# Gate and up adapters as three 256-column products, with factor blocks spread by SBUF transfers

### Which function is being tuned?

```python
def L1_cond(x, W_gate, W_up, W_down, A_gate, B_gate, A_up, B_up, A_down, B_down, lora_indices, layer_idx):
    B, N, H, F = (4, 128, 1024, 2752); L, R, RANK = (1, 16, 16); SCALE = 0.5
    def lora_add(base, inp, A, B):
        Ab = A[layer_idx][lora_indices]          # (batch, 16, in)
        Bb = B[layer_idx][lora_indices]          # (batch, out, 16)
        t = jnp.einsum('bri,bni->bnr', Ab, inp)
        return base + jnp.einsum('bor,bnr->bno', Bb, t) * SCALE
    gate = lora_add(jnp.einsum('bnh,fh->bnf', x, W_gate), x, A_gate, B_gate)
    up = lora_add(jnp.einsum('bnh,fh->bnf', x, W_up), x, A_up, B_up)
    act = jax.nn.silu(gate) * up
    return lora_add(jnp.einsum('bnf,hf->bnh', act, W_down), act, A_down, B_down)

def reference(...):
    x = x + L0_ffn(L0_cond(x, ...), ...)
    x = x + (L1_cond(x, ...) @ sign(weight).T + bias)
    return x
```

### What does the change do?

Each adapter product becomes three matmuls of 256 columns, over the overlapping token spans 0 to 256, 128 to 384 and 256 to 512, each adding into its columns of the same bank. For each span the four blocks of 32 rows of the factors (`lora_b[:, span]`) and of the rank vectors (`lora_t[:, n, span]`) are packed with the combinations of high and low words of the batches that the span covers. In the first part of each group and in the rest of 64 rows, the engines write the packed blocks themselves: six ScalarE copies and four VectorE subtractions a piece. In the six other parts (`nextB`) ScalarE writes one copy of 128 rows (`b_hi`) and VectorE one subtraction (`b_low`) a piece into a new buffer `b_words`, earlier in the part than before, and nine transfers within SBUF on SyncE's queue (`spread_b`) then write `lora_b`: six of high words, of 64 or 32 rows, and three of low words; a row is 3 KB. They wait for the last piece's low word and for the last up adapter of the part in hand. TensorE waits for all nine before the next part's first adapter. One of the two buffers for turned `x` now lies in `b_words`.

```diff
@@ -137,6 +137,15 @@
 T_BANK = 6
 
 
+SPANS = (slice(0, 256), slice(128, 384), slice(256, 512))
+
+HI_BLOCKS = ((0, 0, 0, 64), (2, 64, 64, 64), (0, 64, 0, 32), (1, 0, 32, 32), (1, 96, 64, 32), (2, 0, 96, 32))
+
+LO_BLOCKS = ((0, 96, 0, 0), (1, 32, 32, 0), (1, 64, 64, 2), (2, 32, 96, 2))
+
+SPREAD = len(HI_BLOCKS) + len(LO_BLOCKS) - 1
+
+
 def build_layers(nc, x, cond_index, lora_index, cond_w, W_base, b_base, enc0, enc1, coefs, masks, fourier, scratch,
                  W_gate, W_up, W_down, A_gate, B_gate, A_up, B_up, A_down, B_down, sign_w, bias, identity,
                  own_batch, out):
@@ -185,7 +194,7 @@
         lora_b = sb("lora_b", [P, 3, PT, 2, P], F32R)
 
 
-        lora_t = sb("lora_t", [P, 2, 2, G], F32R)
+        lora_t = sb("lora_t", [P, 2, len(SPANS), 256], F32R)
 
         lora_ad = sb("lora_ad", [P, PT, 4, 64], F32R)
 
@@ -220,7 +229,9 @@
         acc = sb("acc", [P, 10, G], F32)
         gated = sb("gated", [P, G], F32)
         act_f = sb("act_f", [P, G], F32)
-        x_quads = [sb("x_quads", [P, H], F32), nat_down[:].rearrange("p a b -> p (a b)")[:, 2 * H:3 * H]]
+        b_words_sb = sb("b_words", [P, 2, PT, 256], F32)
+        b_hi, b_low = (b_words_sb[:, word].bitcast(F32R) for word in range(2))
+        x_quads = [b_words_sb[:].rearrange("p s j t -> p (s j t)")[:, 0:H], nat_down[:].rearrange("p a b -> p (a b)")[:, 2 * H:3 * H]]
         own_sb = sb("own_sb", [P, GB + 4], F32)
         b_col = sb("b_col", [P, KC], F32)
         bias_col = sb("bias_col", [P, KC], F32)
@@ -255,6 +266,7 @@
         x1_psum, x1_sum, x1_hi, x1_lo = sem("x1_psum"), sem("x1_sum"), sem("x1_hi"), sem("x1_lo")
         rank_psum, rank_moved, rank_step = sem("rank_psum"), sem("rank_moved"), sem("rank_step")
         rank_words, ranks_zeroed = sem("rank_words"), sem("ranks_zeroed")
+        b_spread = sem("b_spread")
         rank_sum, rank_hi, rank_lo = sem("rank_sum"), sem("rank_hi"), sem("rank_lo")
         ranks_added, ranks_moved, ranks_whole = sem("ranks_added"), sem("ranks_moved"), sem("ranks_whole")
         rest_read, rest_psum, rest_moved = sem("rest_read"), sem("rest_psum"), sem("rest_moved")
@@ -389,7 +401,9 @@
 
             def load_x_quads(g, p):
 
-                if p == 1:
+                if p == 0:
+                    sp.wait_ge(b_spread, 16 * SPREAD * (NQ - 1) * g)
+                elif p == 1:
                     sp.wait_ge(piece_turned, piece_number(g - 1, NQ - 1, first_of("DREM", g - 1) + 2))
                 elif p >= 2:
                     sp.wait_ge(xt_turned, 4 * (g - 1) + p - 1)
@@ -428,10 +442,25 @@
                     sp.dma_start(nat_down[32 * quadrant:32 * quadrant + 32, :, 0:32], down_rest[quadrant % 2])\
                       .then_inc(nat_down_full, 16)
 
+            def spread_b(g, q):
+
+                sp.wait_ge(piece_lo, START + low_number(g, q - 1, first_of("nextB", g) + 3))
+                sp.wait_ge(up_psum, START + TILES * g + PT * q)
+                for span, to, row, rows in HI_BLOCKS:
+                    sp.dma_start(lora_b[to:to + rows, span].rearrange("p j t f -> p j (t f)").bitcast(F32),
+                                 b_words_sb[row:row + rows, 0])\
+                      .then_inc(b_spread, 16)
+                for span, to, row, rows in ((0, 96, 0, 32), (1, 32, 32, 64), (2, 32, 96, 32)):
+                    sp.dma_start(lora_b[to:to + rows, span].rearrange("p j t f -> p j (t f)").bitcast(F32),
+                                 b_words_sb[row:row + rows, 1])\
+                      .then_inc(b_spread, 16)
+
             def load_part(g, q):
                 load_sign_part(g, q)
                 for k in range(3, 6):
                     load_gate_up(g, q, NAT_GU + k, q, k)
+                    if k == 3 and not (isinstance(q, int) and q == 0):
+                        spread_b(g, q)
                 for k in range(2):
                     load_gate_up(g, q, NAT_GU + PART_UNITS + k, q + 1, k)
                 sp.wait_ge(piece_turned, piece_number(g, q, first_of("D2", g) + 2))
@@ -457,6 +486,8 @@
                 load_sign_part(g, 6)
                 for k in range(3, 6):
                     load_gate_up(g, NQ - 1, NAT_GU + k, NQ - 1, k)
+                    if k == 3:
+                        spread_b(g, NQ - 1)
                 load_down_rest(g)
                 load_sign_part(g, 7)
 
@@ -619,9 +650,14 @@
 
         HALVES = ((slice(0, P // 2), slice(0, G // 2)), (slice(P // 2, P), slice(G // 2, G)))
 
-        def rest_columns(kind):
-
-            return lora_b_rem[:, kind].rearrange("p t (n f) -> p (t n) f", n=2)[:, 0::3, :]
+        def rank_columns(row, n, column, times):
+
+            columns = lora_t[row:row + 32, n].rearrange("p s t -> p (s t)")[:, column:column + P * times]
+            return columns.rearrange("p (i t) -> p i t", i=times)
+
+        def rest_columns(span):
+
+            return lora_b_rem[:, span].rearrange("p t (n f) -> p (t n) f", n=2)[:, 0::3, :]
 
         def rank_bank_pair(j):
             return ps[:, RANK_BANKS + j, 0:256].rearrange("p (s t) -> p s t", s=2)
@@ -677,12 +713,11 @@
                 act.wait_ge(piece_turned, piece_number(g, q, c) + 1)
                 act.activation(dst, src, func).then_inc(piece_hi, 1)
 
-            def doubled(g, q, c, dsts, src):
+            def spread(g, q, c, spans, src):
 
                 act.wait_ge(piece_turned, piece_number(g, q, c) + 1)
-                for dst, (rows, _) in zip(dsts, HALVES):
-                    for to, _ in HALVES:
-                        last = copy(dst[to], src[rows])
+                for span, to, row, rows in HI_BLOCKS:
+                    last = copy(spans[span][to:to + rows], src[row:row + rows])
                 last.then_inc(piece_hi, 1)
 
             def unit(g, q, name, m):
@@ -708,8 +743,12 @@
                 act.wait_ge(up_psum, START + TILES * g + PT * part)
                 for j in js:
                     c = b_piece(g, name, j)
-                    doubled(g, q, c, [lora_b[:, kind, j].rearrange("p t f -> p (t f)") for kind in range(2)],
-                            bank_of(c)[:, 0:256])
+                    spread(g, q, c, [lora_b[:, span, j].rearrange("p t f -> p (t f)") for span in range(3)],
+                           bank_of(c)[:, 0:256])
+
+            def b_words(g, q, j):
+                c = first_of("nextB", g) + j
+                piece(g, q, c, b_hi[:, j], bank_of(c)[:, 0:256])
 
             def mixing(g, e):
                 p, kh = e // 2, e % 2
@@ -742,10 +781,11 @@
                 act.wait_ge(ranks_zeroed, 3)
                 act.wait_ge(up_psum, START + TILES * g)
                 for n in range(2):
-                    for j in range(4):
-                        tokens = slice(P * j, P * j + P)
-                        last = copy(lora_t[32 * j:32 * j + 32, n, :, tokens],
-                                    act_f[32 * n:32 * n + 32, tokens].unsqueeze(1).to_broadcast([32, 2, P]))
+                    for row, column, times, j in ((0, 0, 1, 0), (32, 128, 2, 1), (64, 384, 2, 2), (96, 640, 1, 3),
+                                                  (96, 0, 1, 0), (32, 640, 1, 3)):
+                        src = act_f[32 * n:32 * n + 32, P * j:P * j + P]
+                        last = copy(rank_columns(row, n, column, times),
+                                    src.unsqueeze(1).to_broadcast([32, times, P]))
                 last.then_inc(rank_hi, 2)
 
             def down_ranks(g):
@@ -823,9 +863,12 @@
                     return
                 unit(g, q, "nextG0", SPLIT_GU + 6)
                 gate_tile(g, q, 2)
+                sign_unit(g, q, "Sq", q)
+                act.wait_ge(up_psum, START + TILES * g + PT * q + 1)
+                for j in range(2):
+                    b_words(g, q, j)
                 act_tile(g, q, 2)
-                sign_unit(g, q, "Sq", q)
-                lora_b_tiles(g, q, "nextB", q + 1)
+                b_words(g, q, 2)
                 unit(g, q, "nextU0", SPLIT_GU + 7)
                 unit(g, q, "nextG1", SPLIT_GU + 8)
 
@@ -929,8 +972,8 @@
                         act.wait_ge(w_stored[v], 16)
                     ranks(g)
                 c = first_of("BREM", g)
-                doubled(g, 0, c, [rest_columns(kind) for kind in range(2)],
-                        bank_of(c)[:, 0:P].rearrange("p (t f) -> p t f", t=2))
+                spread(g, 0, c, [rest_columns(span) for span in range(3)],
+                       bank_of(c)[:, 0:P].rearrange("p (t f) -> p t f", t=2))
 
             def group(g, last):
                 act.wait_ge(x1_psum, 8 * g + KC)
@@ -1007,11 +1050,12 @@
                 dve.wait_ge(piece_hi, piece_number(g, q, c) + 1)
                 lo(dst, src, hi).then_inc(piece_lo, 1)
 
-            def doubled_low(g, q, c, kinds, src):
+            def spread_low(g, q, c, spans, src):
 
                 dve.wait_ge(piece_hi, piece_number(g, q, c) + 1)
-                for kind, (rows, _) in enumerate(HALVES):
```

(49 more changed lines are left out.)

### Where does the old version spend its time?

One profiled execution on the slowest core, in us unless ns is written; L12 is line 12 of the kernel. 1 busy time (PEld: TensorE's weight loads), 2 busy tenths in 40 slices (PEclk: granted clock), 3 DMA queues, 4 the chain that ended last, 5 costly groups with the idle time before them and its releaser, 6 DMA issues.

```text
span 1912.0 us, 31027 instructions
## 1 busy us (share of the span) xinstructions
PE 1894.1 (99%) x8912; PEld 1587.8 (83%) x8912; DVE 1473.4 (77%) x2471; ACT 754.2 (39%) x1417; POOL 541.9 (28%) x935
## 2 busy tenths in 40 slices
PE   7999999999999999999999999999999999999999
PEld 6888888888888888888888888888888888888887
DVE  6987777777778777777777877777887778777786
ACT  4453433344344444333434333434334433334431
POOL 3652122214324221221523322222061322222100
PEclk9999999999999999999999999999999999999999
DMA  9875544544576555443657555555355655556412
GB/s 235 182 144 108 107 100 99 109 95 127 151 140 128 122 101 115 99 99 71 157 138 140 122 120 111 111 107 105 69 157 138 121 121 123 111 111 122 96 41 44
DMA packets 329652, 224.65 MB, mean 117 GB/s; under 512 B 182120, under 2 KB 320232, under 8 KB 329568
## 3 DMA queue, kind: packets, MB, share of 16 engines
q1 hardware_dynamic: 289920, 194.72, 46.8%
q0 software_dynamic: 36352, 24.19, 6.9%
q10 hardware_dynamic: 3296, 4.72, 0.7%
HBM read 210.64 MB, written 12.58 MB: 117 GB/s over the span
## 4 chain that ended last, share of the span: by engine, by line
PE 97%; DVE 1%; DMA 1%; issue 1%; SPq 0%; POOLq 0%; ACT 0%; DVEq 0%; POOL 0%
PE ps L1623 28%; PE ps L1625 28%; PE ps L1624 28%; PE ps L1843 4%; PE ps L1689 2%; PE ps L1690 2%; PE ps L1770 2%; PE ps L1643 1%; PE ps L1708 1%; DMA nat_down<-x 0%; PE ps L1653 0%; DMA nat_c<-L_cond_weights 0%; PE ps L1887 0%; PE ps L1874 0%; DVE hidden L990 0%
## 5 line engine op out<-in xcount | busy, mean ns | idle before, releaser
L1623 PE MATMUL ps<-x,split 128*128 128x512 f32 x1376 | 537.5, 391 | 0.3 <-DVE split L990 0.3
L1625 PE MATMUL ps<-x,split 128*128 128x512 f32 x1376 | 536.3, 390 | 0.0
L1624 PE MATMUL ps<-x,split 128*128 128x512 f32 x1376 | 535.4, 389 | 0.0
L678 ACT ACTIVATE split<-ps 128x512 fp32r<-128x512 f32 x344 | 203.1, 599 | 432.3 <-DVE ps L1004 429.3
L570 POOL DMA_DIRECT2D nat_ad<-L_cond_A_down x224 | 136.9, 618 | 747.8 <-DVE ps L1004 738.5
L1625 PEld LDWEIGHTS ps<-x,split 128*128 128x128 f32 x1376 | 258.3, 188 | 55.8
L1624 PEld LDWEIGHTS ps<-x,split 128*128 128x128 f32 x1376 | 258.4, 188 | 54.9
L1623 PEld LDWEIGHTS ps<-x,split 128*128 128x128 f32 x1376 | 259.0, 188 | 48.1 <-DVE split L990 0.5
L1623 PE MATMUL ps<-hidden 128*128 128x512 f32 x672 | 261.5, 389 | 0.0
L1624 PE MATMUL ps<-hidden 128*128 128x512 f32 x672 | 261.5, 389 | 0.0
L1625 PE MATMUL ps<-hidden 128*128 128x512 f32 x672 | 261.4, 389 | 0.0
(11 more groups left out here) (145 smaller groups left out, 2652.9 us busy)
## 6 DMA issues: line engine op xcount, KB each, us to landing
nat<-L_cond_W_gate SPq DMA_DIRECT2D x336, 128.0 KB
nat<-L_cond_W_up SPq DMA_DIRECT2D x336, 128.0 KB
nat_down<-L_cond_W_down SPq DMA_DIRECT2D x112, 384.0 KB, 6.4
nat_a<-L_ffn_weight SPq DMA_DIRECT2D x128, 128.0 KB, 4.6
nat<-effective_weight SPq DMA_DIRECT2D x24, 512.0 KB
nat<-x SPq DMA_DIRECT2D x16, 512.0 KB
nat_b<-L_cond_B_gate POOLq DMA_DIRECT2D x224, 24.0 KB, 2.3
nat_b<-L_cond_B_up POOLq DMA_DIRECT2D x224, 24.0 KB, 2.4
```

The costliest lines, as they stand in the source:

```text
L678: act.activation(dst, src, func).then_inc(piece_hi, 1)
L1623: pe.matmul(dst, a[0], b[0], start=first, stop=False)
L1624: pe.matmul(dst, a[0], b[1], start=False, stop=False)
L1625: return pe.matmul(dst, a[1], b[0], start=False, stop=last)
```

### How long did it take before?

| | before |
|---|---|
| time, median of 3 | 1914.21 us (1912.9 to 1915.78) |
| profiled execution, its own time | 1913.66 us |
| span in the profile | 1912.0 us |
| PE busy (TensorE matmuls) | 1894.1 us, 99% |
| PEld busy (TensorE weight loads) | 1587.8 us, 83% |
| DVE busy (VectorE) | 1473.4 us, 77% |
| ACT busy (ScalarE) | 754.2 us, 39% |
| granted TensorE clock | 9 in all 40 slices (90% or more) |
| hardware DMA queue q1 | 289920 packets, 194.72 MB, 46.8% of 16 engines |
| chain that ended last | PE 97%, DVE 1%, DMA 1%, issue 1% |

### What happened to the run time?

Faster: a run takes 0.62% less time than it did.

| | before | after |
|---|---|---|
| time, median of 6 each | 1914.86 us | 1902.53 us (1901.02 to 1904.9) |
| ratio, with its 95% interval | | 0.9938 (0.9925 to 0.9951) |
| span in the profile | 1912.0 us | 1900.6 us |

What follows compares the result with a forecast made beforehand. TensorE, busy for 99% of the span, was taken to bound the kernel. Of 20.2 us or 15 us from narrower adapter products, 19 was taken, with nothing counted for VectorE and ScalarE: 1895 us, between 1890 and 1902.

Steps and rivals of the forecast that it cites:

- The gain of the products: On TensorE, each of 176 adapter products takes 0.115 us less, 20.2 us in all; 19 us was taken.
- another row: A run of 256-column matmuls elsewhere, at 0.125 us each, by which the 176 products would gain 15 us.
- The heads of the groups: VectorE and ScalarE gain a little work there; both have idle time, so nothing was counted.
- The transfers: Nine a part, 1.18 MB, awaited by TensorE: landing in 14 us of the 23 available, 9 us to spare.
- The rival of the forecast: Nine transfers behind weight loads land 3 us late in each of 24 parts: 72 us, 1967 us; slower had 0.08.

### Why the forecast of 1895 us fell short

**The main cause.** The narrower products gave what was forecast, and about a third of it was lost again in the head of the first token group (group 0), the stretch in which its first factor blocks and rank vectors are written. There the change makes ScalarE copy six blocks a factor piece instead of four, VectorE subtract four instead of two, and ScalarE write the rank vectors in twelve copies instead of eight. TensorE waits on that chain four times between 94 and 131 us. With the old counts put back in that head alone the kernel took 1895.82 us, 19.5 less than the kernel before on the same chip; the changed kernel took 1902.53, 12.3 less than the kernel before beside it. With the extra work put alone into the old kernel it took 1919.79 us against 1915.33.

**The gain of the products: right.** The forecast read 0.115 us a product from the distance of starts in the old trace, or 20.2 us for 176, and took 19, as another row gave 15. The two traces give 0.466 against 0.353 us a product, 20.0 us. Reading the distance and not the duration mattered: a matmul of 256 columns has a duration of 0.28 us and one of 512 has 0.40, but in a run they add 0.115 and 0.23.

**The heads of the groups: the step that failed.** The forecast said that VectorE and ScalarE gain a little work in the heads of the groups, that both have idle time, and counted nothing. The idle time was the mean over the span, 23% for VectorE and 61% for ScalarE. In group 0's head ScalarE ran from 83 to 92 us in the old trace without a gap, VectorE nearly so, and TensorE reached the factors of the rest (the group's last 64 hidden rows) 1.4 us after they were ready. The change put 2.7 us more on ScalarE and 2.3 us more on VectorE ahead of that point. TensorE lost 5.8 us there by the two profiles, where the forecast had nothing, and 6.7 us by the medians with and without the extra counts. In the heads of the other three groups the same extra work cost nothing, as TensorE waits only 0.2 us between 140 and 1890 us. There the pieces are written long before they are needed: in the second group ScalarE copies the factors from 515 to 555 us, and TensorE uses them from 566 on.

**Why fewer rows did not help.** Six copies of 64 or 32 rows write the same 256 rows a piece as four of 64 did, and four subtractions of 32 rows the same 128 as two of 64. But a copy from PSUM of 256 columns took 0.38 us at either height, and a subtraction 0.42 us. For such a copy the Trainium skill, "VectorE: DVE Perf Modes", in its section on the TRN2 errata, has a table that goes by the elements per row: for ScalarE 172 cycles and, with no speed-up by a faster mode, one more for each, at 1.2 GHz. An estimate by it is 428 / 1.2 = 357 ns. The trace agrees to 6%.

**The transfers: right that they cost nothing, wrong in size.** The forecast had 14 us from the last up adapter to the landing and 9 us to spare. The trace leaves 3.0 to 7.0 us. The last low word was ready 2.9 us (median) after the last up adapter, as estimated, but the issues began only 4.6 us after it (3.4 to 7.2), as weight loads stand ahead of them on the queue; the nine took 5.8 us instead of 5, and landing took 7.8 us after issue instead of 6 (medians). Without the nine transfers the kernel took 1902.77 us, no less than with them. The rival of the forecast, a landing 3 us too late in each of 24 parts and 1967 us, did not happen, but was nearer than thought. The Trainium skill, "DMA: Bandwidth & Descriptors", in its section on the anatomy of one DMA, gives for a single transfer issued by GpSimd about 2.0 us and the bytes at 436 GB/s; for 96 KB that is an estimate of 2.2 us. The trace has far more for these, which SyncE issues in a row behind other loads: 6.3 us was the shortest.

**Left over.** About 1 us more went at the ends of the groups, where TensorE now arrives 0.1 to 0.3 us too early; this is read from the traces, and no run tried it. How the 5.8 us divide between ScalarE and VectorE is only roughly settled: with ScalarE's counts alone put back the kernel took 1900.4 us, 2.1 less than the changed kernel, and by the profiles 2.2 us come back with ScalarE's counts and 3.6 more with VectorE's.

### What carries over to other kernels?

Where one engine sets the time, columns taken off its path give back what the distance of starts says, not the duration: here 0.113 us a product, against 0.115 read from the old trace. Extra work on the other engines must be checked in every place that it is added, above all in the heads, before the pipeline is filled: the slack there is the time between "ready" and "reached" in the timeline, not the idle share of the page. Splitting a copy into blocks of fewer rows cost a whole copy for each block here. The transfers, with 3 us or more to spare, spread the blocks of the inner parts at no cost; in a head without slack the blocks should stay tall.

### What was not expected of the hardware?

In the profile of the changed kernel without its nine transfers the granted clock of TensorE fell after two of the stops. Windows of that profile (busy us of PE, PEld, DVE, ACT and POOL with counts; granted clock; DMA share; GB/s):

```profile
96.00:98.00 2.00, 0.63 (x4) 0.43 (x4) 1.50 (x5) 0.88 (x3) 1.28 (x2) 1.00 0.00 0
98.00:100.00 2.00, 0.90 (x8) 0.69 (x6) 1.86 (x4) 0.83 (x2) 0.28 (x1) 1.00 0.64 116
100.00:104.00 4.00, 3.70 (x10) 2.88 (x11) 2.69 (x7) 3.75 (x10) 0.00 (x0) 0.59 0.38 110
104.00:106.00 2.00, 2.00 (x10) 1.66 (x9) 1.92 (x4) 0.60 (x1) 0.00 (x0) 0.97 0.10 26
```

TensorE had been busy for 1.53 of the 4 us before. From 100 to 104 us the mean granted clock was 0.59, most of it at the lower level, 1.2 GHz; matmuls of 512 columns started 0.43 us apart instead of 0.23, and between 100.64 and 104.28 us nine distances took 3.64 us instead of 2.05. In the profile of the changed kernel the same stops came without this fall.

Yet the fall cost nothing in the end. VectorE and ScalarE went on meanwhile, so that the stop of 1.0 us that follows in the changed kernel is missing here and the last one is 0.6 us instead of 0.9; the 200 matmuls from the 441st on take 48.67 us in both profiles. Here the lower clock took its time from the waits that the chain of VectorE and ScalarE would have imposed anyway.

Such falls seem to go with the stops. The mean granted clock was 0.999 or less in four of the six executions of the changed kernel, in all four without the transfers and in two of the eight of the old kernel with the extra work. It was 1.000 in the 12 executions of the old kernel beside them and in the four with both engines' counts put back, all without these stops, but also in the four with ScalarE's counts alone put back, where two stops remain. Where the clock fell in those other executions, and what it cost them, the record does not show.
